# Router weights as eight extra columns of the output products, and the first rotary product on GpSimd

**Profiler page.** The page is one execution under the profiler, slowest core; times in us unless marked ns, Lnnn a source line. Parts: engine busy times, 40 slices in busy tenths (PEclk is TensorE's granted clock), DMA queues, the critical chain, the costliest instruction groups (busy, mean ns, idle before and its releaser), DMA issues.

```text
span 921.5 us, 18462 instructions
## 1 busy us (share of the span) xinstructions
PE 849.3 (92%) x5652; PEld 785.5 (85%) x5653; DVE 587.8 (64%) x1199; ACT 458.9 (50%) x931; POOL 316.9 (34%) x420
## 2 busy tenths in 40 slices
PE   4877999999999999998899999989999999999994
PEld 3666887888888887887889999989999999999994
DVE  4577877678686777877976578854444444444441
ACT  5446455364654546455544334435555555555551
POOL 3002022130221303113166477604444544544442
PEclk9899999999999999999999999999999999999997
DMA  7610015060330604832233499752333333333321
GB/s 251 206 70 1 1 60 200 0 257 0 125 132 0 257 0 179 291 130 92 97 102 96 144 279 309 227 194 44 53 51 51 51 44 51 49 50 53 38 38 18
DMA packets 53199, 98.85 MB, mean 107 GB/s; under 512 B 10162, under 2 KB 43540, under 8 KB 50196
## 3 DMA queue, kind: packets, MB, share of 16 engines
q1 hardware_dynamic: 36916, 77.87, 25.8%
q0 software_dynamic: 14448, 18.06, 10.9%
q10 hardware_dynamic: 1792, 2.36, 0.7%
HBM read 72.36 MB, written 48.40 MB: 131 GB/s over the span
## 4 chain that ended last, share of the span: by engine, by line
PE 53%; issue 14%; DVE 13%; POOL 10%; DMA 3%; ACT 3%; SPq 2%; DVEq 0%; POOLq 0%; ACTq 0%
PE psum L139 17%; PE psum L1691 15%; PE psum L1224 14%; POOL slot_rows L742 5%; DVE row_max L1775 2%; DVE rope L1835 2%; SPq L495 1%; PE psum L1521 1%; DVE probs L1778 1%; DMA slot_rows<-w_sb,rows 1%; DVE att L1797 1%; DVE u_t L1830 1%; DMA x_slot<-slot_rows 1%; PE psum L1650 1%; POOL coef L665 1%
## 5 line engine op out<-in xcount | busy, mean ns | idle before, releaser
L1691 PE MATMUL psum<-w_sb,h_t 128*128 x852 | 144.8, 326 | 0.0
L820 POOL DMA_INDIRECT out<-y_slot,tokens x71 | 111.2, 1567 | 94.9 <-ACT y_slot L1189 62.5
L1691 PEld LDWEIGHTS psum<-w_sb,h_t 128*128 128x128 f32 x852 | 137.5, 190 | 0.0
L661 POOL TENSOR_TENSOR coef<-coef,minus_half 128x4 f32<-128x4 f32 x8 | 8.2, 1021 | 241.6 <-DVE coef L1813 241.6
L139 PE MATMUL psum<-xs_t_hi,ws_hi 128*128 128x256 f32 (+1 forms) x291 | 83.7, 288 | 3.1 <-DVE xs_t_both L2069 2.1
L139 PE MATMUL psum<-xs_t_rest,ws_rest 97*128 97x256 f32 (+1 forms) x291 | 82.8, 284 | 0.0
L139 PE MATMUL psum<-xs_t_lo,ws_hi 128*128 128x256 f32 (+1 forms) x291 | 82.6, 284 | 0.0
L139 PE MATMUL psum<-xs_t_both,ws_both 128*128 128x256 f32 (+1 forms) x291 | 82.5, 284 | 0.0
L139 PE MATMUL psum<-xs_t_hi,ws_lo 128*128 128x256 f32 (+1 forms) x291 | 82.1, 282 | 0.0
L2286 DVE TENSOR_SCALAR h_t<-psum 128x512 f32<-128x512 f32 (+1 forms) x39 | 25.1, 644 | 77.2 <-PE psum L139 77.2
L742 POOL DMA_INDIRECT slot_rows<-w_sb,rows x64 | 65.8, 1028 | 19.3 <-issue 17.8
(11 more groups left out here) (307 smaller groups left out, 2422.7 us busy)
## 6 DMA issues: line engine op xcount, KB each, us to landing
slot_rows<-pad_rows SPq DMA_DIRECT2D x8, 3104.0 KB, 14.5
w_sb<-patches SPq DMA_DIRECT2D x7, 1536.0 KB, 6.7
w<-w SPq DMA_DIRECT2D x8, 1152.0 KB, 8.5
x_slot<-slot_rows SPq DMA_DIRECT2D x32, 194.0 KB, 2.5
w_sb<-w POOLq DMA_DIRECT2D x8, 576.0 KB, 6.9
out_rows<-h_of_groups SPq DMA_DIRECT2D x16, 192.0 KB, 3.5
out<-out_rows SPq DMA_DIRECT2D x16, 192.0 KB, 3.4
h_of_groups<-h SPq DMA_DIRECT2D x6, 384.0 KB, 2.5
```

The costliest lines, as they stand in the source:

```text
L820: pool.indirect_dma_start(out=d["out"], out_offset=bass.IndirectOffsetOnAxis(ap=tokens[:, at:at + 1], axis=0), in_=y_slot[:, at, 1, :], in ...
L1691: m = pe.matmul(psum[:, row_tiles(s)[j], 0:EMB], h_t[par][:, c, P * j:P * j + P], w2[:, bass.ds(e, 1), c, :].rearrange("p a n -> p (a n)") ...
```

**Timings so far.**

| | before |
|---|---|
| median of the timed runs | 922.62 us |
| profiled execution, own time | 923.47 us |
| its span | 921.5 us |
| PE (TensorE) busy | 849.3 us, 92% |
| DVE (VectorE) busy | 587.8 us, 64% |
| ACT (ScalarE) busy | 458.9 us, 50% |
| POOL (GpSimd) busy | 316.9 us, 34% |
| 180 to 240 us (one loop body and a little more) | PE 56.38, DVE 44.43, ACT 29.88, POOL 12.34 us of 60; granted clock 1.00 |
| 520 to 700 us | PE 172.90 us of 180, POOL 94.68 |

**Computes.**

```python
t = conv16x16(x) + conv_b                      # 64 tokens of each image
h = attention(t, 12 heads) @ wo.T + bo         # softmax attention within an image
xn = norm(norm(h)) * gamma + beta              # over 192
u, v, base = split(silu(xn @ uv_W + uv_b))     # 384, 384, 128
q, k = rope(base[..., None, :] * gamma_qk + beta_qk)
kern = relu(q @ k.T / 128 + bias) ** 2         # within an image
h2 = h + (u * (kern @ v)) @ o_W + o_b + norm(h)
x3 = norm(h2)
logits = x3 @ Wr.T                             # the router, 8 experts
gates = softmax(top2(logits))
y = sum_of_2_experts(gates, relu(x3 @ W1 + b1) @ W2 + b2)
out = h2 + y + 0.2 * (relu(x3 @ sW1 + sb1) @ sW2 + sb2)
```

**Modification.** It does two things in the tower and one at its start. `w_o`, `w_gau` and `b_gau` get eight more columns, computed once on the chip: the output weights times the router's weights, from which the mean over the 192 rows has been taken ("flat"). The products `proj` and `gau` and all steps behind them up to x3 are 200 wide instead of 192, and the logits are x3's last eight columns, so that `route` is gone. GpSimd makes the first rotary product behind its own two, and `rope_first` is gone from VectorE. At the start, four small weights have a semaphore of their own and are loaded ahead of the others, three more arrays are loaded, and ScalarE and VectorE wait for all weights later. ScalarE also takes `exp(g, 2)` behind `tanh_of(b, 5)`.

```diff
+WIDE = EMB + NE
...
-    h1 = kept("h1", [P, SUB, EMB])
+    h1 = kept("h1", [P, SUB, WIDE])
...
-    w_o = kept("w_o_sb", [HC + 1, 2, EMB])
+    w_o = kept("w_o_sb", [HC + 1, 2, WIDE])
     rel_bias = kept("rel_bias_sb", [P, P])
-    w_gau = kept("w_gau_sb", [P, EC, EMB])
-    b_gau = kept("b_gau_sb", [P, EMB])
-    w_route = kept("w_route_sb", [P, 2, NE])
...
-    h2 = kept("h2", [P, SUB, EMB])
-    x3 = kept("x3", [P, SUB, EMB])
+    h2_at = kept.at
+    h2 = kept("h2", [P, SUB, WIDE])
+    x3 = kept("x3", [P, SUB, WIDE])
...
+    query_weights = [(head_mask, d["head_mask"]), (qk_gain, d["qk_gain"]), (qk_shift, d["qk_shift"]), (rope, d["rope"])]
     weights += [
-        (head_mask, d["head_mask"]),
-        (w_o, d["w_o"]), (gamma, d["ln_gamma"]), (beta, d["ln_beta"]),
-        (qk_gain, d["qk_gain"]), (qk_shift, d["qk_shift"]), (rope, d["rope"]), (rel_bias, d["rel_bias"]),
-        (w_gau, d["w_gau"]), (w_route, d["w_route"]), (consts, d["consts"]),
+        (w_o[:, :, 0:EMB], d["w_o"]), (gamma, d["ln_gamma"]), (beta, d["ln_beta"]), (rel_bias, d["rel_bias"]),
+        (w_gau[:, :, 0:EMB], d["w_gau"]), (w_route, d["w_route"]), (consts, d["consts"]),
     ]
+    weights += [(w_o_turned, d["w_o_turned"]), (w_gau_turned, d["w_gau_turned"]), (b_gau_turned, d["b_gau_turned"])]
...
+        for tile, src in query_weights:
+            sp.dma_start(tile[:], src).then_inc(query_weights_in, 16)
...
+            pool.tensor_tensor(by_image(rope_1), of_base(base[:, 0, :]), table(0), ALU.mult).then_inc(rope_1_ready, 1)
...
         def front(g):
             coef1(g)
             rope_second(g)
+            pool.wait_ge(route_columns, 3)
...
-            act.activation(h1[:, s, :], psum[:, 5, 2 * P:2 * P + EMB], ACT.Copy).then_inc(h1_ready, 1)
+            act.activation(h1[:, s, :], psum[:, 5, 2 * P:2 * P + WIDE], ACT.Copy).then_inc(h1_ready, 1)
...
         def both(g):
             b = g - 1
             residual(b)
-            exp(g, 2)
             att_t_out(g, 0)
             tanh_of(b, 5)
+            exp(g, 2)
             h1_out(g, 0)
             round_patches(g + 1, (0, 2))
...
-        act.wait_ge(weights_in, ALL_WEIGHTS)
+        act.wait_ge(query_weights_in, 64)
         q_a_out(0)
         k_out(0)
         v_out(0, 0)
         v_out(0, 1)
+        act.wait_ge(weights_in, ALL_WEIGHTS)
...
         def proj(g, s):
             pe.wait_ge(att_t_ready, SUB * g + s + 1)
-            two(psum[:, 5, 2 * P:2 * P + EMB], lambda k, j: att_t[0:k, s % 2, j, :], lambda k, j: w_o[0:k, j, :]).then_inc(proj_done, 1)
+            two(psum[:, 5, 2 * P:2 * P + WIDE], lambda k, j: att_t[0:k, s % 2, j, :], lambda k, j: w_o[0:k, j, :]).then_inc(proj_done, 1)
...
-                    m = mm(psum[:, 7 - half, EMB * (s % 2):EMB * (s % 2) + EMB], gated[:, c, P * s:P * s + P],
+                    m = mm(psum[:, 7 - half, WIDE * (s % 2):WIDE * (s % 2) + WIDE], gated[:, c, P * s:P * s + P],
                            w_gau[:, c, :], c == 0, c == EC - 1)
...
-        def route(g, subtiles):
-            pe.wait_ge(x3_t_ready, 2 * g + 2)
-            for s in subtiles:
+        def route_sums():
+            for j in range(2):
+                k = TAIL if j else P
+                m = mm(psum[:, 5, 0:NE], sums[0:k, :], w_route[0:k, j, :], j == 0, j == 1)
+            m.then_inc(route_products, 1)
+
+        def o_route():
+            pe.wait_ge(route_flat, 1)
+            for half in range(2):
+                at = O_ROUTE_AT + NE * half
                 for j in range(2):
                     k = TAIL if j else P
-                    m = mm(psum[:, 5, NE * s:NE * s + NE], x3_t[0:k, j, P * s:P * s + P], w_route[0:k, j, :], j == 0, j == 1)
-            m.then_inc(route_done, 1)
+                    m = mm(psum[0:HC + 1, 5, at:at + NE], w_o_turned[0:k, j, half, :], w_route_flat[0:k, j, :], j == 0, j == 1)
+            m.then_inc(route_products, 1)
+
+        def gau_route():
+            pe.wait_ge(fold_ready, N_FOLDS)
+            for c in range(EC):
+                at = NE * c
+                for j in range(2):
+                    k = TAIL if j else P
+                    mm(psum[:, 7, at:at + NE], w_gau_turned[0:k, j, P * c:P * c + P], w_route_flat[0:k, j, :], j == 0, j == 1)
+            pe.wait_ge(route_flat, 2)
+            for j in range(2):
+                k = TAIL if j else P
+                m = mm(psum[:, 7, B_ROUTE_AT:B_ROUTE_AT + NE], sums[0:k, :], b_route[0:k, j, :], j == 0, j == 1)
+            m.then_inc(route_products, 1)
...
+            gau_route()
             qk(g + 1, 0)
             qk(g + 1, 1)
+            pe.wait_ge(route_columns, 3)
             turn_xn(g, 0)
             turn_xn(g, 1)
...
-            route(b, (0, 1))
             scores(g + 1, 2)
-            route(b, (2, 3))
             pv(g + 1, 1)
...
+        route_sums()
...
+        o_route()
         pv(0, 0)
         scores(0, 2)
         pv(0, 1)
+        pe.wait_ge(route_columns, 1)
...
+            if k == 0:
+                least(dve, rope_1_ready, g)
...
-        def rope_first(g):
-            dve.wait_ge(silu_ready, 9 * g + 1)
-            dve.tensor_tensor(by_image(rope_1), of_base(base[:, 0, :]), table(0), ALU.mult).then_inc(rope_1_ready, 1)
 
...
         def logits_out(g):
-            dve.wait_ge(route_done, 2 * g + 2)
-            dve.tensor_copy(logits_all[:, bass.ds(SUB * g, SUB), :], psum[:, 5, 0:SUB * NE].rearrange("p (s e) -> p s e", e=NE)).then_inc(logits_read, 1)
+            dve.wait_ge(x3_ready, SUB * g + SUB)
+            dve.tensor_copy(logits_all[:, bass.ds(SUB * g, SUB), :], x3[:, :, EMB:WIDE]).then_inc(logits_read, 1)
+
+        def flat_route():
+            dve.wait_ge(route_products, 1)
+            dve.scalar_tensor_tensor(w_route_flat[:], psum[:, 5, 0:NE].unsqueeze(1).broadcast_to([P, 2, NE]), -1.0 / EMB,
+                                     w_route[:], ALU.mult, ALU.add).then_inc(route_flat, 1)
+            dve.wait_ge(route_flat, 1)
+            dve.tensor_tensor(b_route[:], w_route_flat[:], b_gau_turned[:].unsqueeze(2).broadcast_to([P, 2, NE]), ALU.mult).then_inc(route_flat, 1)
+
+        def o_route_out():
+            dve.wait_ge(route_products, 2)
+            dve.tensor_copy(w_o[:, :, EMB:WIDE], psum[0:HC + 1, 5, O_ROUTE_AT:O_ROUTE_AT + 2 * NE].rearrange("p (h e) -> p h e", e=NE)).then_inc(route_columns, 1)
+
+        def gau_route_out():
+            dve.wait_ge(route_products, 3)
+            dve.tensor_copy(w_gau[:, :, EMB:WIDE], psum[:, 7, 0:EC * NE].rearrange("p (c e) -> p c e", e=NE)).then_inc(route_columns, 1)
+            dve.tensor_copy(b_gau[:, EMB:WIDE], psum[:, 7, B_ROUTE_AT:B_ROUTE_AT + NE]).then_inc(route_columns, 1)
 
...
-            rope_first(g)
...
-        dve.wait_ge(weights_in, ALL_WEIGHTS)
+        dve.wait_ge(query_weights_in, 64)
         rotary_tables()
         qk_out(0)
+        dve.wait_ge(weights_in, ALL_WEIGHTS)
         shift(0, 0)
         shift(0, 1)
+        flat_route()
         probs_t_out(0, 0)
         probs_t_out(0, 1)
+        o_route_out()
         normalise(0, 0)
         shift(0, 2)
```

More of the change, by code:

```diff
@@ L70, in declare @@
         qk_gain=[P, 2, 2], qk_shift=[P, 2, 2], rope=[P, 2, L], rel_bias=[P, P], w_gau=[P, EC, EMB],
-        b_gau=[1, EMB], w_route=[P, 2, NE], w1=[NE, P, 3, HID], w2=[P, NE, HK, EMB], b2=[1, NE * EMB],
+        b_gau=[1, EMB], w_route=[P, 2, NE], w_o_turned=[P, 2, 2, HC + 1], w_gau_turned=[P, 2, E_GAU], b_gau_turned=[P, 2], w1=[NE, P, 3, HID], w2=[P, NE, HK, EMB], b2=[1, NE * EMB],
         ws1=[P, 3, HID], ws2=[P, HK, EMB], bs2=[1, EMB], consts=[P, 2 * P + 2 * NE + 1],
@@ L225, in tower @@
     uv_end = kept.at
-    w_o = kept("w_o_sb", [HC + 1, 2, EMB])
+    w_o = kept("w_o_sb", [HC + 1, 2, WIDE])
     rel_bias = kept("rel_bias_sb", [P, P])
-    w_gau = kept("w_gau_sb", [P, EC, EMB])
-    b_gau = kept("b_gau_sb", [P, EMB])
-    w_route = kept("w_route_sb", [P, 2, NE])
+    w_gau = kept("w_gau_sb", [P, EC, WIDE])
+    b_gau = kept("b_gau_sb", [P, WIDE])
     rope_tab = kept("rope_tab", [P, 3, 2, L])
-    h1_plus = kept("h1_plus", [P, SUB, EMB])
+    h1_plus = kept("h1_plus", [P, SUB, WIDE])
     beta = h1_plus[:].rearrange("p s e -> p (s e)")[:, 0:2 * REST].rearrange("p (j r) -> p j r", r=REST)
@@ L244, in tower @@
     biased = kept("biased", [P, SUB, P])
+    gated_at = kept.at
     gated = kept("gated", [P, EC, GT])
-    h2 = kept("h2", [P, SUB, EMB])
-    x3 = kept("x3", [P, SUB, EMB])
+    h2_at = kept.at
+    h2 = kept("h2", [P, SUB, WIDE])
+    x3 = kept("x3", [P, SUB, WIDE])
     x3_t = gated[:, 0:2]
     end_at = kept.at
+    in_gated, in_h2 = Floor(nc, gated_at), Floor(nc, h2_at)
+    w_o_turned = in_gated("w_o_turned_sb", [P, 2, 2, HC + 1])
+    w_gau_turned = in_gated("w_gau_turned_sb", [P, 2, E_GAU])
+    assert in_gated.at <= h2_at
+    w_route = in_h2("w_route_sb", [P, 2, NE])
+    b_gau_turned = in_h2("b_gau_turned_sb", [P, 2])
+    w_route_flat = in_h2("w_route_flat", [P, 2, NE])
+    b_route = in_h2("b_route", [P, 2, NE])
```

(51 more changed lines are left out.)

**Predicted.** VectorE's chain was taken to bound the tower loop, PE the last body. Gains of 18.6 + 1.5 - 2 = 18 us, some perhaps caught by other waits, put the likeliest time at 906 us, range 899 to 915 us.

**Outcome.** Run time went down by 1.7%.

The changed kernel takes 907.67 us, the median of four runs (905.82 to 910.65); the kernel before took 922.14 us beside it. The ratio is 0.9834, with a 95% interval of 0.9803 to 0.9866; it is taken over all runs of both, and the two medians alone give 0.9843.

The account below looks back on a forecast made before the run.

Parts of the forecast that it names:

- the mechanism given: Tower loop: VectorE ends last; moving its 2.48 us rotary product and dropping 1.28 and 1.24 us of router products shortens the path.
- start: Kernel start: small weights first save 3 us of idle time; router's preparation and later arrival of weights take back some 1.5.
- first body: First loop body in the tower: expected to gain some 1 us.
- six loop bodies (groups 1 to 7): Tower loop: about 2.6 us expected from each of six bodies, 15.6 us.
- last group, up to the variance of h2: Last body, where PE is the limit: about 2 us of router products expected to go.
- the rest: The experts' part, behind the tower: expected to stay as it is.
- eight columns: About forty products a group on PE: extra columns cost an estimated 0.3 us a group, 2 us in all.
- PE can follow VectorE forward: Loop body: with router products of 1.28 and 1.24 us gone, PE does not become the next limit.
- The 3 us for the idle time: Kernel start: most of VectorE's 3.78 us and PE's 3.55 us of idle time saved by loading small weights first.
- The router's preparation and the three more arrays: Kernel start: router's preparation and the later arrival of all weights take back some 1.5 us.
- The strongest way to slower: Every group: GpSimd's third product holds up VectorE's u_t and normalise by 2.4 us, 19 us in all; about 925 us.
- The rival: GpSimd's third product delays VectorE 2.4 us a group, giving about 925 us; slower by over 1% had chance 0.03.

**Why the prediction was right, and where only its sum was.**

The time fell inside the range, 1.7 us from the forecast of 906 us, and by the mechanism given: VectorE's step left the path. It did not fall by the terms given, and that the sum came so near is partly luck. Gains in us, the measured ones from one trace of each kernel, between the starts of VectorE's step that hands the variance of h (once a group) or of h2 to GpSimd:

| part | forecast | between the traces |
|---|---|---|
| start | 1.5 | 5.4 |
| first body | 1 | 1.5 |
| six loop bodies (groups 1 to 7) | 15.6 | 3.1 |
| last group, up to the variance of h2 | 2 | 3.3 |
| the rest | 0 | 1.5 |
| eight columns | -2 | within the above |
| sum | 18, put at 16.6 | 14.9 |

The loop gave a fifth of what it was to give, and the start, the last group and the rest gave 10.2 us where 3.5 were forecast.

**The main cause.** VectorE ended last in the middle of every loop body, and there the change takes out its longest step, the rotary product of 2.7 us, together with the router's products that would have made VectorE wait next. This was shown from both sides. With only the product moved, the kernel before took 916.1 us instead of 923.7. With the product back on VectorE in the changed kernel, and products that nobody reads on PE where the router's had been, it took 917.1 us instead of 907.7. (With the product back and nothing in the router's place it took 925.5 us, but about 8 of those 18 us are PE's clock, as told below, and not the product.) Moving the product alone, with the router as it was, gave 0.8 us in each loop body, since VectorE then waited 1.84 us for the last router product; both parts together gave 1.6 us. The start, changed alone, gave 3.5 us of the 14.5. The router's columns were never run alone.

**The gain of a loop body, put at 2.6 us, was 1.6 us in three of the five bodies between groups 1 and 6, and 0.1 us in the other two; the sixth was 1.9 us longer than before.** This is the step that was mis-sized. The forecast had no term for the copy of the logits, which took 0.18 us in the kernel before, from PSUM. It now reads x3 from SBUF and stands right behind u_t, where GpSimd adds to h_plus, and it took 1.17 us, until the very end of that sum. With the copy moved behind the next max and subtraction it took 0.17 us, the body came down from 54.3 to 53.28 us and the kernel to 902.4 us; the six loop bodies of that trace gained 14.7 us. 55.93 - 53.28 = 2.65 us: the 2.6 us were right for what the change made possible, and 1.0 us of it was spent on a wait that the change made itself. The same hold had stood in the trace of the kernel before: its eight rotary products took 1.2 us at the shortest and 2.7 us in the median, and the six that took 2.7 us or more had each started just behind the start of that same sum (in one body the sum ran from 204.58 to 206.38 us, the product from 204.75 to 207.47 us). The Trainium skill, on its page "SBUF — State Buffer", section "Who interferes with whom", states that VectorE and GpSimd share one pair of ports as an exclusive lock, and that a VectorE step with two SBUF inputs contends with a GpSimd step that reads SBUF. Of a VectorE step in a two-port mode, which a copy within SBUF can enter, the Trainium skill says in the same section that whichever engine issues first has the pair for its whole instruction. The trace agrees with both: the product and the copy were held, and u_t, with one input in SBUF and one in PSUM, took 0.69 us beside the sum as always. That the copy ran in a two-port mode is not shown by any trace.

**"PE can follow VectorE forward" was right, but left out what idle time does to PE.** In two of the five bodies the granted clock fell to 0.50 (1.2 GHz of 2.4) behind waits of PE of 0.52 and some 1.1 us, in a stretch where the router's products had kept it busier; such a body took 55.86 us instead of 54.31, 3.1 us for the two. How much this can cost showed with the product back on VectorE: PE waited 2.06 and 1.18 us in the body looked at, the clock fell in all five bodies, and they took 57.7 to 58.7 us. With 2.5 us of products that nobody reads put back on PE the clock stayed up in the five bodies, they took 56.14 us, and the kernel 917.1 instead of 925.5 us. Between groups 6 and 7 the clock fell too, and the stretch took 58.9 us instead of 57.0. That loss can't be put down to the missing router products: with them in place the clock also fell there when only the start was changed (58.3 us) and when only the product was moved (57.4 us), and in the changed kernel with ScalarE's old order it did not fall and the stretch took 55.9 us.

**The start, put at 1.5 us net, was worth 3.5 us** (changed alone, 920.3 against 923.7 us; 2.0 to 5.1 by the interval), and 5.4 us between the two traces. The 3 us for the idle time fit that. The router's preparation and the three more arrays, put at 1.5 us, were not measured by themselves: the start changed alone has neither. And single traces don't price the start. With the new start the first variance came at 60.9 to 64.9 us, and with the old one at 66.4 us in the kernel before but at 63.1 us where only the rotary product was moved, with the low clock in different places.

**The strongest way to slower** was that GpSimd's third product holds up VectorE by 2.4 us a group. It did not: it runs from 248.91 to 251.27 us, beside steps of VectorE of unchanged length. The rival had the right mechanism and the wrong step: it was the sum behind it that held VectorE, by 1.0 us, and through the copy of the logits.

**The eight columns** were put at 0.3 us a group, without the working. The changed kernel with the product back and PE filled, which has the old chain on VectorE, had bodies 0.2 us longer than the kernel before.

**The last group**, put at 2 us for the router's products, gave 3.3 us between its variance of h and that of h2. The traces bear out that it was the router: this stretch took 56.7 to 57.0 us in all five with the router's columns, wherever the rotary product was made and in either order of ScalarE, and 59.2 to 60.3 us in the three without. What gave the 1.5 us behind it stays open.

**What to carry to other kernels.**

When a step leaves the engine that ends last, ask what that engine does next and what it will wait for: here half of the gain needed a second change that removed that wait. Look at what a rerouted copy reads and what GpSimd does in that moment; a VectorE step several times longer than its shortest sibling may be held by a GpSimd step that began just ahead of it, as here, and moving it by one place in the list can be worth 0.6% of the kernel. Work taken off TensorE where it isn't the limit is not always free: see whether the wait that opens there is followed by a lower granted clock.

**What the runs showed of the hardware.**

- A copy of 128x32 within SBUF took 1.17 us when it started 0.75 us after a GpSimd sum of 1.88 us, 1.83 us when it started 0.09 us after, and 0.17 us once the sum was over; a product of 128x1024 took 2.7 to 2.9 us beside such a sum and 1.2 us without. The max (0.95 us) and u_t (0.69 us), which read PSUM and at most one SBUF operand, kept their length beside the same sum; the subtraction (0.96 us) kept its length beside a GpSimd product.
- The clock fell after waits of PE that held little work: in the kernel with the product back, PE was busy for 0.65 of 2.60 us and the clock went to 0.50 in that stretch. The same lists of steps gave a fall in one body and none in the next: in the changed kernel two of five bodies, with nearly equal waits (0.52 and 1.15 us in the body at 148 us that had the fall, 0.52 and 1.10 us at 258 us in one that had none; the second wait was 1.12 us at 367 us with a fall and at 313 us without).
- More work made the kernel faster: with 2.5 us of unread products in each body it took 917.1 instead of 925.5 us (ratios to the kernel before 0.9951 and 1.0031, whose intervals lie apart).
